# A graph layer's gather loop: VectorE's kept operands move from PSUM to SBUF, and one product moves to ScalarE

### Which function is being tuned?

```python
def _agg(ent, rel, head, tail, etype, fc_w, fc_b):
    a_input = jnp.concatenate([ent[head], ent[tail]], axis=-1)
    e_input = jnp.sum((a_input @ fc_w.T + fc_b) * rel[etype], axis=-1)
    e = leaky_relu(e_input, 0.2)
    m = segment_max(e, head)
    exp_e = jnp.exp(e - m[head])
    alpha = exp_e / segment_sum(exp_e, head)[head]
    return segment_sum(ent[tail] * alpha[:, None], head) + ent
...
edge_index = (src, dst)              # 50,000 edges, sorted by dst; 50,000 nodes; 64 channels
for _ in range(2):                   # two hops
    ent = _agg(ent, relation_emb, head, tail, edge_type, fc_w, fc_b)
    ent = ent / maximum(norm(ent), 1e-12)
out = layernorm(x + ent)
```

### What was edited?

In hop 0's loop the end marks, the iota and the intermediate results `rd`, `rs`, `m`, `r`, `t` are read from SBUF; the two copies at the loop's head and the two small copies in each chunk go. In hop 1 the product of the centred rows with the reciprocal root is made by ScalarE, in 14 copies of 128x64 with a scale for each partition, and a new semaphore tells it that the scales are there. VectorE waits for ScalarE's last copy of the chunk before ahead of overwriting `v`.

```diff
-        kept_end, keep = psR[1][:, 0:T], psR[1][:, T:]
-        kept_rd, kept_rs, kept_iota = keep[:, 0:K], keep[:, K:2 * K], keep[:, 2 * K:2 * K + R]
-        kept_m, kept_r, kept_t = (keep[0:PN, 2 * K + R + n * KN:2 * K + R + (n + 1) * KN] for n in range(3))
...
+                    if h == 1:
+                        if not static:
+                            act.wait_ge(s_wr[b], 16 * K * i)
+                        act.wait_ge(s_scale, j + 1)
+                        for k in range(K):
+                            last = sc_.activation(rowO[:, b, k, 0:C], v[:, k, :], ACT.Copy, scale=rs[:, k:k + 1])
+                        last.then_inc(s_row, 1)
...
-                if kept:
-                    link(ve.tensor_scalar(kept_m, m, 1.0, None, ALU.mult))
-                ve.scalar_tensor_tensor(xc[0:PN, b, :, :], wide(kept_m if kept else m, KN, C, PN), 1.0 / C, X,
+                ve.scalar_tensor_tensor(xc[0:PN, b, :, :], wide(m, KN, C, PN), 1.0 / C, X,
...
-                if kept:
-                    link(ve.tensor_scalar(kept_r, r, 1.0, None, ALU.mult))
-                link(ve.tensor_tensor(xr[0:PN, b, :, 0:WT], xr[0:PN, b, :, 0:WT], wide(kept_r if kept else r, KN, WT, PN), ALU.mult))
+                link(ve.tensor_tensor(xr[0:PN, b, :, 0:WT], xr[0:PN, b, :, 0:WT], wide(r, KN, WT, PN), ALU.mult))
...
-                t_ = kept_t if kept else t
-                link(ve.scalar_tensor_tensor(t_, s, -1.0, dev, ALU.mult, ALU.mult))
-                ve.tensor_tensor(xc[0:PN, b, :, :], xc[0:PN, b, :, :], wide(t_, KN, C, PN), ALU.mult).then_inc(s_node, 1)
+                link(ve.scalar_tensor_tensor(t, s, -1.0, dev, ALU.mult, ALU.mult))
+                ve.tensor_tensor(xc[0:PN, b, :, :], xc[0:PN, b, :, :], wide(t, KN, C, PN), ALU.mult).then_inc(s_node, 1)
...
-                rd_, rs_ = (kept_rd, kept_rs) if kept else (rd, rs)
+                rd_, rs_ = rd, rs
+                if h == 1 and not stored:
+                    dve.wait_ge(s_row, pr - 1)
...
-                    link(ve.reciprocal(rs[:, 0:K0], rs[:, 0:K0]))
-                    link(ve.tensor_tensor(rowO[:, b, 0:K0, 0:C], vv, wide(rs[:, 0:K0], K0), ALU.mult))
+                    if K0 == 1:
+                        link(ve.reciprocal(rs[:, 0:1], rs[:, 0:1]))
+                        link(ve.tensor_tensor(rowO[:, b, 0:1, 0:C], vv, wide(rs[:, 0:1], 1), ALU.mult))
+                    else:
+                        ve.tensor_copy(place[:, b, :], write_f[:, cols(pr - 1)])
+                        ve.reciprocal(rs[:, :], rs[:, :]).then_inc(s_scale, 1)
...
-            link(ve.tensor_copy(kept_end, first_end[:, :]))
-            link(ve.tensor_copy(kept_iota, iota_r[:, :]))
...
-                    iota_, end_, rd_ = (kept_iota, kept_end, kept_rd) if kept else (iota_r, first_end, rd)
+                    iota_, end_, rd_ = iota_r, first_end, rd
...
-                        ve.tensor_copy(place[:, b, :], write_f[:, cc]).then_inc(s_row, 1)
...
-                              kept=h == 0)
```

More of the change, by code:

```diff
@@ L258, in build_gnn @@
         psK, psY = psR
-        kept_end, keep = psR[1][:, 0:T], psR[1][:, T:]
-        kept_rd, kept_rs, kept_iota = keep[:, 0:K], keep[:, K:2 * K], keep[:, 2 * K:2 * K + R]
-        kept_m, kept_r, kept_t = (keep[0:PN, 2 * K + R + n * KN:2 * K + R + (n + 1) * KN] for n in range(3))
-        assert T + 2 * K + R + 3 * KN <= 512
         s_src = sem("heads_loaded")
@@ L343, in build_gnn @@
         s_ask = sem("roots_asked")
+        s_scale = sem("last_scales_ready")
         s_rt = sem("roots_ready")
@@ L1058, in _, with node_centre @@
             ss_, w, nrm, dev, ssv, r, m, m2, s, t = (ns[0:PN, n, :] for n in range(10))
-            def node_centre(j, b, i, kept):
+            def node_centre(j, b, i):
                 X = xr[0:PN, b, :, 0:C]
@@ L1088, in node_scales, with node_rows @@
                 ve.tensor_tensor(w, t, ssv, ALU.mult).then_inc(s_nroot, 1)
-            def node_rows(j, b, kept):
-                if kept:
-                    link(ve.tensor_scalar(kept_r, r, 1.0, None, ALU.mult))
-                link(ve.tensor_tensor(xr[0:PN, b, :, 0:WT], xr[0:PN, b, :, 0:WT], wide(kept_r if kept else r, KN, WT, PN), ALU.mult))
+            def node_rows(j, b):
+                link(ve.tensor_tensor(xr[0:PN, b, :, 0:WT], xr[0:PN, b, :, 0:WT], wide(r, KN, WT, PN), ALU.mult))
                 ve.memset(xr[0:PN, b, :, C:CO], 1.0)
@@ L1340, in nothing, with finish @@
                 pass
-            def finish(h, K0, b, rowsH, rowsX, root, pr, agg, meanwhile, free, stored=True, i=0, kept=False, between=nothing):
+            def finish(h, K0, b, rowsH, rowsX, root, pr, agg, meanwhile, free, stored=True, i=0, between=nothing):
                 vv = v[:, 0:K0, :]
-                rd_, rs_ = (kept_rd, kept_rs) if kept else (rd, rs)
+                rd_, rs_ = rd, rs
+                if h == 1 and not stored:
+                    dve.wait_ge(s_row, pr - 1)
                 link(ve.tensor_tensor(vv, agg, wide(rd_[:, 0:K0], K0), ALU.mult))
@@ L1435, in _ @@
             dve.sem_inc(s_kept, 1)
-            dve.wait_ge(s_digc, 1)
-            link(ve.tensor_copy(kept_end, first_end[:, :]))
-            link(ve.tensor_copy(kept_iota, iota_r[:, :]))
-            PER = (36, 30)
+            PER = (34, 28)
             for h in range(2):
@@ L1444, in _, with chunk @@
                 link(ve.memset(first[:, :], 0.0))
-                def chunk(j, b, static, ahead, i, nodes=h == 0, look=None, taking=None, kept=False, seam=False, h=h, nr=nr, r0=r0, e0=e0, x0=x0):
+                def chunk(j, b, static, ahead, i, nodes=h == 0, look=None, taking=None, seam=False, h=h, nr=nr, r0=r0, e0=e0, x0=x0):
                     cc = cols(j)
@@ L1485, in chunk @@
                     if nodes:
-                        node_centre(j, b, i, kept)
+                        node_centre(j, b, i)
                     link(ve.tensor_copy(XI[:, :, 0], S[:, :, K]))
@@ L1523, in rest @@
                             node_scales(j)
-                            node_rows(j, b, kept)
+                            node_rows(j, b)
                         if look:
@@ L1534, in chunk @@
                     finish(h, K, b, H, rowX[:, b, :, :], r0 + j * nr, j + 1, S[:, 0:C, 1:K + 1].rearrange("p c k -> p k c"), (capture, rest), free,
-                           static and i == 0, i, kept, seam_root if seam else nothing)
+                           static and (i == 0 if h == 0 else j == 0), i, seam_root if seam else nothing)
                     if h == 1:
-                        ve.tensor_copy(place[:, b, :], write_f[:, cc]).then_inc(s_row, 1)
                         if look:
@@ L1545, in pair @@
                         chunk(i * 2 + b, b, static, True, i, look=(q, 1 - b, i + 1 + b) if h == 1 else None,
-                              taking=(q - 1,) if h == 1 and not (static and b == 0) else None,
-                              kept=h == 0)
+                              taking=(q - 1,) if h == 1 and not (static and b == 0) else None)
                 link.base += link.n
@@ L1567, in _ @@
                     finish(h, 1, 0, seam_row.unsqueeze(1), seam_x.unsqueeze(1), r0 + NCH * nr, NCH + 1, first[:, 0:C].unsqueeze(1),
-                           (nothing, nothing), nothing)
+                           (nothing, nothing), nothing, False)
                     ve.tensor_copy(capm[:, 0:1], rs[:, 0:1]).then_inc(s_si, 1)
```

### What did one profiled run look like?

The page is one execution under the profiler, slowest core; times in us unless marked ns, Lnnn a source line. Parts: engine busy times, 40 slices in busy tenths (PEclk is TensorE's granted clock), DMA queues, the critical chain, the costliest instruction groups (busy, mean ns, idle before and its releaser), DMA issues. The chain is left out here.

```text
span 2608.5 us, 20564 instructions
## 1 busy us (share of the span) xinstructions
PE 989.0 (38%) x3413; PEld 616.2 (24%) x3413; DVE 1850.1 (71%) x3728; ACT 865.8 (33%) x1590; POOL 1753.9 (67%) x1607
## 2 busy tenths in 40 slices
PE   5466123333233333333245354343434434343300
PEld 5355111111111111111134233232322323232200
DVE  8999856755765765665765888676776767677663
ACT  3233046655655655655322111111111111111111
POOL 1000277777777777777773777777777777777776
PEclk9999999999999999999985666666566566666555
DMA  5355234454354445445233222122222212122110
GB/s 138 88 141 150 68 88 122 112 144 129 105 142 133 113 133 139 114 126 142 79 124 135 84 89 92 57 91 71 77 79 69 93 56 92 58 89 64 41 47 13
DMA packets 92081, 255.90 MB, mean 98 GB/s; under 512 B 32117, under 2 KB 39318, under 8 KB 92042
## 3 DMA queue, kind: packets, MB, share of 16 engines
q1 hardware_dynamic: 39859, 183.42, 22.8%
q0 software_dynamic: 50368, 71.78, 11.2%
q10 hardware_dynamic: 1815, 0.27, 0.1%
HBM read 157.80 MB, written 102.23 MB: 100 GB/s over the span
## 5 line engine op out<-in xcount | busy, mean ns | idle before, releaser
L595 POOL DMA_INDIRECT area<-rows,gi x1176 | 1283.2, 1091 | 420.1 <-issue 387.4
L637 POOL DMA_INDIRECT out<-area,place x392 | 457.0, 1166 | 119.5 <-issue 119.5
L793 PE MATMUL psR<-area,row_t 128*98 128x512 f16 (+1 forms) x896 | 300.8, 502 | 464.6 <-DVE area L1262 414.3
L776 PE MATMUL psR<-area 128*128 128x392 f16 x392 | 198.7, 507 | 289.0 <-ACT area L924 249.1
L793 PEld LDWEIGHTS psR<-area,row_t 128*98 128x98 f16 x896 | 142.1, 174 | 618.1 <-DVE area L1262 426.9
L972 ACT ACTIVATE area<-area 128x896 f32<-128x896 f32 x84 | 79.8, 950 | 581.3 <-DVE area L1347 427.8
L699 PE MATMUL psP<-V,vT 128*125 128x80 f32 (+2 forms) x794 | 183.1, 423 | 177.2 <-ACT vT L881 165.1
L957 ACT ACTIVATE ex<-dl 128x28 f32<-128x28 f32 x56 | 12.7, 226 | 689.2 <-DVE dl L1481 689.2
L924 ACT ACTIVATE area<-iota_h,half_hi 128x392 f16<-128x392 f16 x392 | 237.5, 606 | 0.0
L1458 DVE TENSOR_TENSOR sc<-area 128x280 f32<-128x280 f32 x28 | 12.9, 460 | 302.0 <-DMA area<-rows,gi 301.9
L802 PE MATMUL psT<-ones,area 98*128 98x1 f32 x728 | 158.6, 351 | 170.6 <-DVE area L1262 170.6
(11 more groups left out here) (302 smaller groups left out, 2253.3 us busy)
## 6 DMA issues: line engine op xcount, KB each, us to landing
rows<-area SPq DMA_DIRECT2D x50, 787.5 KB
area<-tail_digits SPq DMA_DIRECT2D x28, 896.0 KB, 4.5
rows<-area SPq DMA_DIRECT2D x28, 735.0 KB, 3.7
area<-rows SPq DMA_DIRECT2D x28, 735.0 KB, 4.1
area<-rows SPq DMA_DIRECT2D x25, 787.5 KB
area<-rows,gi POOLq DMA_INDIRECT x1176
head_xs<-area SPq DMA_DIRECT2D x28, 448.0 KB, 2.6
area<-head_xs SPq DMA_DIRECT2D x28, 448.0 KB, 4.8
```

Of the source, the lines that this page charges most:

```text
L595: pool.indirect_dma_start(out=to[:, b, k, 0:tab.shape[1]], out_offset=None, in_=tab, in_offset=bass.IndirectOffsetOnAxis(ap=gi[:, b, n, k: ...
L637: pool.indirect_dma_start(out=out, out_offset=bass.IndirectOffsetOnAxis(ap=place[:, b, k:k + 1].bitcast(U32), axis=0), in_=rowO[:, b, k, 0 ...
L776: te.matmul(psC, sign_lo[:, (s0 + k) % KS, :], sign_hi[:, (s0 + k) % KS, :], start=static and t0 + k == 0, stop=True, skip_group_check=True)
L793: te.matmul(psR[g % 2][0:HH, 0:w], row_t[:, n, c, :], hot_lo[:, c, 4 * g * P:4 * g * P + w], start=c == 0 and n == 0, stop=c == HB - 1 and ...
```

### How fast was the old version?

| what | value |
|---|---|
| time, median of three runs (lowest to highest) | 2611.1 us (2608.16 to 2612.84) |
| profiled execution: its own time, its span | 2610.44 us, 2608.5 us |
| busy: PE, DVE, ACT, POOL | 989.0, 1850.1, 865.8, 1753.9 us |
| POOL: L595, gathers, x1176, mean of one | 1283.2 us, 1091 ns |
| POOL: L637, writes of hop 1, x392, mean of one | 457.0 us, 1166 ns |
| DVE idle ahead of L1458 (hop 0, first use of gathered rows), ended by the gathers | 301.9 us |
| DVE idle ahead of L1346, ended by the writes of hop 1 | 202.9 us |
| POOL busy from 500 to 1100 us (hop 0's loop) | 449.9 of 600 us |
| POOL busy from 1700 to 2300 us (hop 1's loop) | 476.9 of 600 us |
| hop 0, one chunk, DVE operations with an operand in PSUM: L1454, L1067, L1346, L1506, L1355, L1094, L1100 | 0.44, 1.22, 1.68, 1.11, 1.09, 1.57, 1.22 us |

### What happened to the run time?

Slower: a run takes 2.0% more time than it did.

The kernel after took 2661.12 us (median of 8 runs, 2655.43 to 2671.55) against 2610.81 us before (median of 8 runs, 2606.28 to 2612.84). The ratio is 1.0199, 95% interval 1.018 to 1.0218: 50 us slower. The profiled execution took 2657.6 us, with a span of 2655.6 us.

The account below looks back on a forecast made before the run. GpSimd's queue of indirect DMAs was taken to set the pace of both loops: 2611 us, plus 84 for new holds in hop 0, less 10 in hop 1, gives about 2685 us, range 2650 to 2715.

Parts of the forecast that it names:

- GpSimd's gathers set the pace of hop 0: Hop 0: GpSimd's queue of 289 indirect gathers fills 400 us with only issue gaps between, 1.38 us each.
- A VectorE operation whose two inputs both lie in SBUF holds a gather that begins inside it: Hop 0 product: reciprocal in PSUM, gather takes 0.94 us; both inputs in SBUF, 2.06 us, ending 0.78 us after the product.
- Six operations a chunk would add 3.5 to 4.2 us, 84 us in 24 chunks: Hop 0: six long VectorE operations per chunk become holding ones, adding 84 us over 24 chunks, all on GpSimd's path.
- The upper value: Hop 0: about 4.2 us a chunk, from each operation's duration laid over a gather period of 1.24 us.
- The lower value: Hop 0: nearer 3.5 us a chunk, laid over the timeline, where a held gather shifts the next ones; 84 us in 24 chunks.
- All 4 us of delay in a chunk come from VectorE: Hop 0: a 28-gather chunk takes 38.8 us against a 34.7 us floor; the about 4 us of delays come from VectorE.
- what the slower gathers give back: Hop 0: no such term; the 84 us of added holds were counted whole, all on GpSimd's path.
- Hop 1 would give back 6 to 13 us: Hop 1: removing VectorE's product, which held a gather 0.22 us here or 0.48 us by formula, returns 6 to 13 us over 28 chunks.
- the reckoning with any phase: Formula over a 1.24 us gather period: an operation of d holds d x d / 2.48 us if shorter, else d - 0.62.
- ScalarE has room for the 14 copies a chunk in hop 1: Hop 1: ScalarE's 14 copies have room, as GpSimd writes a chunk's rows only a chunk later.

### Why was the prediction right in its direction, and where its sum was off?

**GpSimd's gathers set the pace of hop 0.** Right. With the change the gathers of hop 0 became 65.6 us busier, their stretch 47.5 us longer, and the span of the profiled execution 47.1 us longer. VectorE only waited longer for rows (301.9 to 357.8 us).

**A VectorE operation whose two inputs both lie in SBUF holds a gather that begins inside it.** Right, and the main cause of the outcome. With nothing changed but the memory that holds the kept operands, SBUF instead of PSUM, the kernel took 2654.98 us against 2611.39, 43.6 of the 50 us. The other 6 us were not isolated: the profiled executions of this kernel and of the kernel after lie only 2.9 us apart (2654.74 against 2657.6 us), 2.3 us of it in hop 0's stretch (1130.8 against 1133.1 us), and the kernel after spreads from 2655.43 to 2671.55 us. A held gather ends about 0.8 us after the operation; a free one takes 0.94 us.

The Trainium skill, "SBUF — State Buffer", section "Who interferes with whom", states that a VectorE instruction with two SBUF inputs contends with a GpSimd instruction that reads SBUF, that the ports they share are an exclusive lock, and that the order of issue decides which of the two waits. The traces agree for a gather that begins inside the operation: with the reciprocal in PSUM the gather took 0.94 us, with it in SBUF 1.70 us. They show nothing of the reverse, VectorE held by a gather: in the kernel after the product of the node rows with `r` began inside a running gather in all 24 chunks and still took 1.56 to 1.57 us, as it had before with `r` in PSUM. The same section tells of a probe in which `tensor_tensor` did not stall a DMA; for these indirect gathers the traces show that it does, and the measurement decides.

**Six operations a chunk would add 3.5 to 4.2 us, 84 us in 24 chunks.** As a sum before anything is given back this was right: the six held gathers for 82.3 us, 79.7 us more than before. Which operation holds how much was not right. The upper value, 4.2 us a chunk or 101 us in all, took it that an operation meets the gathers, one every 1.24 us, at any phase. By that the product with `rs` (L1355) would hold gathers for 0.48 us a chunk, 11.5 us in all, and the product with the end marks for 11.9 us; they held 1.4 and 17.4 us. The products with `rd` and with `r` would hold 25 and 23 us, and held 18.3 and 16.1 us. Phases repeat from chunk to chunk, since VectorE's work starts when a gather lands, so each operation meets a gather nearly always or nearly never. The lower value, 3.5 us a chunk or 84 us, came from laying the operations over the timeline; its shares are not on record, so how much of its agreement is luck can't be told.

**All 4 us of delay in a chunk come from VectorE.** Wrong in part. Before the change the holds made 2.7 us a chunk (63.6 us in 24 chunks), and another 1.2 us were GpSimd's six pauses, 31.8 us in sum, of 4 to 6.7 us each in a queue whose gap in hop 0 is otherwise 0.30 us. They stood in the trace before; the prediction took the mean of 1.38 us a gather for a steady pace and didn't ask what it was made of.

**What was missing: what the slower gathers give back.** This term of the sum was put at nothing and measured 34 us. The prediction took the 84 us as net. First, the sum with the head rows (L1347) had held a gather in 23 of 24 chunks before, 15.9 us in all, and holds none after, because the product ahead of it has shifted the gathers. Second, the six pauses shrank from 31.8 to 13.7 us, because the stores of node rows were through when they began. So 79.7 us more of holds by the six, less 15.9, plus 1.6 us in the other operations, make 65.4 us of busy time in the 24 chunks, 65.6 in the whole hop, and less 18.1 us of pauses the 47.5 us. That a store under way lengthens the pauses was shown by leaving one out of the kernel before, that of the nodes' own results: the pauses fell by 18.1 us, and the kernel took 2586.59 us against 2611.39.

**Hop 1 would give back 6 to 13 us.** Too much. In the kernel after, hop 1 took 1172.9 us against 1173.4, with GpSimd 0.3 us less busy. With the move to ScalarE alone the kernel took 2607.04 us against 2611.39, 4.4 us less, and GpSimd was 3.1 us less busy in hop 1. The product had held gathers and writes for only 5.2 us in 28 chunks, 0.2 us each, close to the 0.22 us that the one chunk looked at had shown; the 0.48 us of the reckoning with any phase was the worse guide, and other operations' holds grew when it went.

**ScalarE has room for the 14 copies a chunk in hop 1.** Right: they are 96.7 us of busy time more, and hop 1 got no longer.

The time landed at 2661 us, 24 us under the 2685 forecast, mainly because the two give-backs (34 us) were left out and hop 1's gain (10 us) was put in, which hardly came: two errors of opposite sign.

### What carries over to other kernels?

Where GpSimd issues indirect DMAs back to back and VectorE has slack, read the durations of the DMAs against VectorE's timeline: here a DMA that began inside a VectorE operation with two SBUF inputs ended 0.8 us after it, held by it, and keeping one small operand of that operation in PSUM kept it free. Holds don't add up: the first shifts the queue and may shield what comes next, so sum over the timeline of a whole period and look at which holds go, too. Before taking a queue's mean period as its pace, list the gaps above the usual one; a rare long pause can shrink or grow with the traffic that it falls on.

### What did the runs show of the hardware?

- In hop 0 GpSimd's queue pauses once in 112 gathers of 128 rows, without a wait that the profile shows, for 2.1 us at the least and 6.8 us at most, in all six traces. In hop 1, where gathers and writes alternate in groups of 14, no trace has such a pause. Large transfers of another queue that are already under way lengthen it. It could be that it waits for its own earlier gathers to land, behind those transfers; this was not tested.
- The times of the kernel after spread over 16 us (2655.43 to 2671.55), those of before over 7 us. Its pauses lie close to the point where they turn long, which may be why; no trace of a slower execution was taken.
- Taking traffic away need not save time. Without one store the kernel before ran 24.8 us faster. The same edit made the kernel after no faster (2667.19 against 2661.12 us, with overlapping times): its pauses grew from 13.7 to 28.0 us, as the reload that follows was issued 1.7 to 4.2 us ahead of four of them and was under way when they began.
- The granted clock of TensorE in hop 0 was 0.98 in some executions, nearly all at the level of 2.4 GHz, and 0.51 in others, nearly all at 1.2 GHz. Hop 0 of the kernel with only hop 1's product moved, at 0.51, took 1086.4 us, and that of the kernel before, at 0.98, 1085.6 us: TensorE is off the path there.
- A gather that is already running when the operation begins was not held. In the kernel after the product of the node rows with `r` began 0.44 us or more into a running gather, and that gather took its 0.94 to 0.95 us; the next one, which began inside the product, was the one held:

```profile
767.81 0.94 POOL L591 DMA_INDIRECT area<-rows,gi  x1 [0.30 <-issue]
...
768.27 1.57 DVE L1093 TENSOR_TENSOR area<-area,ns 125x1360 f32<-125x1360 f32 x1
...
769.06 1.60 POOL L591 DMA_INDIRECT area<-rows,gi  x1 [0.30 <-issue]
```
